# Router scores of the next graph summed over partitions on GpSimd, two steps later, in a graph layer with Strassen-Winograd products

## Chip, core and metric

The kernel runs on one core of one Trainium2 chip. The metric is the device time of one execution in microseconds (us); lower is better. PE is TensorE, DVE is VectorE, ACT is ScalarE, POOL is GpSimd, SP is the engine that issues most of the transfers. A name such as SPq is the instruction queue of that engine.

## What is computed

There are 16 graphs of 1024 nodes with 1024 features, all in float32. Each graph picks one of four expert matrices by the score of its mean row; the features are multiplied by the expert and by the adjacency matrix, a batch normalisation by expert follows, and then a residual and a layer normalisation.

```
scores = x.mean(axis=1) @ router_w + router_b
top1 = jnp.argmax(scores, axis=-1)
W = expert_w[top1]
support = jnp.einsum('bnh,bhk->bnk', x, W)
out = jnp.einsum('bnm,bmk->bnk', adj, support)
...
y = (out - m) * inv * bn_gamma[top1][:, None, :] + bn_beta[top1][:, None, :]
return jax.nn.relu(y)
...
x = _layernorm(x + _L0_gnn_ref(x, adj, ...), axis=-1)
```

## The kernel before, in words

For each graph the kernel makes two products of 1024 x 1024 matrices, which it calls runs. Run 0 makes `zT` from the rows of x and the transposed adjacency matrix, run 1 makes `out` from the chosen expert and `zT`. Each run is a Strassen-Winograd scheme of seven steps on blocks of 512, so a graph has 14 steps, numbered j = 0 to 13 (`STEPS` = 7, `ALL` = 14). A step is two pairs, u = 0 and u = 1; a pair is 24 matmuls of 128x128 by 128x512. Below, "pair (9, 1)" is step 9, u = 1. Each operand is split in a high and a low part (`s_hi`, `s_lo`, `t_hi`, `t_lo`): ACT makes the high parts, DVE the low ones, and PE takes the product of high by high, high by low and low by high, which is why there are three matmuls for each block. The buffers hold four pairs, so ACT and DVE prepare a pair two steps ahead, and they can't begin it before PE is through with the pair that used its buffer.

There are two sets of PSUM banks, `acc[0]` and `acc[1]`, and the steps take them in turn. After a step, ACT or DVE takes the sum out of its set: ACT in `evacuate`, DVE in `add_product` (after steps 1 and 5 of each run) and `add_c22`. The order on every engine is that of the code; semaphores join them. PE waits at the start of a pair for its low parts (`lo_ready`) and, at the start of most steps, for the set of banks to be free (`dve_evac`, `act_evac`).

The work of the router stands between these steps. While graph b is in its runs, GpSimd's queue sums the rows of graph b + 1 in eight transfers that add in SBUF (`sum_rows`), into `xs`, which is a quarter of `out`. In `share_out`, DVE waits for the eighth, turns and reduces the sums over the free axis, multiplies with the router's weights and leaves `shares`, 128 partitions by 8 scores. These have to be added up over the partitions. PE does it with a matmul of `shares` by a column of ones, in `score`, between the two pairs of step 9 (s = 2 of run 1), into the last bank of `acc[0]`. That bank has to be free: step 8 had written its product there, and DVE's `add_product(b, 8)` has to be through with it (`dve_evac`, the second wait in front of the matmul). In `choose`, DVE adds the bias, takes the maximum and its index. SP reads the index in `load_experts` in the next turn of the loop and loads that expert, when step 3 of the next graph has been prepared.

DVE does `share_out(b + 1)` at the end of its step 7, and `choose(b + 1)` at the end of its step 8, ahead of which comes `add_product(b, 8)`. For the first graph the same stands in run 0: `share_out(0)` after step 0, `choose(0)` after step 1, and PE's matmul between the pairs of step 2. The loops of all engines run 15 times; the second run of the last graph stands behind them, without router work for a next graph. A matmul that spreads the choices (L395) stands there at the place of the score's, behind the same wait for DVE. After the last product come the batch normalisation's factors and a pass over all graphs that is mostly transfers.

Of the kernel before, what the change touches and what calls it, by code (L numbers as in the profile page):

```python
# [9 lines left out]
ALU = mybir.AluOpType  # L10
# [23 lines left out]
def graph_layer(nc, x, adj, router_w, router_b, expert_w, bn_gamma, bn_beta, y):  # L34
# [24 lines left out]
    with ExitStack() as whole:  # L59
# [48 lines left out]
        r_b = sb("r_b", [1, SCORES])  # L108
        quadrant_sums = sb("quadrant_sums", [P, H // QUADRANT])
        shares = sb("shares", [P, SCORES])  # L110
        scores = sb("scores", [1, SCORES])
        best = sb("best", [1, 8])
        best_at = sb("best_at", [1, 8], U32)
        is_expert = sb("is_expert", [P, E, B])
# [8 lines left out]
        acc = [whole.enter_context(nc.psum_tensor(f"acc{i}", [P, HC, BANK], F32)) for i in range(2)]  # L123
        tile_ps = [acc[t // 2][:, 2 * (t % 2):2 * (t % 2) + 2, :].rearrange("p a b -> p (a b)") for t in range(4)]

        p_first_scores = acc[1][0:1, HC - 1, 0:SCORES]
        p_scores = acc[0][0:1, HC - 1, 0:SCORES]
        p_gb = acc[0][:, 0, 0:GB]
        p_choice = acc[0][:, HC - 1, 0:B]

# [77 lines left out]
        with nc.Block() as block:  # L208
# [91 lines left out]
            @block.gpsimd  # L300
            def _(pool):
                pool.memset(ones[:], 1.0).then_inc(const_ready, 1)
                pool.memset(ident[:], 0.0).then_inc(const_ready, 1)
                pool.wait_ge(const_ready, 2)
                pool.affine_select(out=ident[:], in_=ident[:], compare_op=ALU.not_equal, fill=1.0, base=0,
                                   pattern=[[-1, P]], channel_multiplier=1).then_inc(const_ready, 1)
                pool.memset(minus_half[:], -0.5).then_inc(const_ready, 1)

                def sum_rows(b, c, into, landed):

                    if landed is not None:
                        pool.wait_ge(x_summed, landed)
                        pool.sem_inc(carried, 1)
                        pool.dma_start(into, x_rows[b, c], accum_op=ALU.add).then_inc(x_summed, 16)
                    else:
                        pool.dma_start(into, x_rows[b, c]).then_inc(x_summed, 16)


                pool.wait_ge(l_in[0], 64)
                for c in range(C):  # L320
                    sum_rows(0, c, xs[:, 2 * (c % 2):2 * (c % 2) + 2, :], c // 2 * 32 if c > 1 else None)
                with pool.Fori(0, B - 1) as b:
                    pool.wait_ge(shares_ready, b + 1)
                    pool.wait_ge(out_stored[1], b * 16 + 16)
                    pool.wait_ge(squared, b * C + 1)
                    pool.sem_inc(carried, 1)
                    for c in range(C):
                        sum_rows(b + 1, c, xs[:, 0:2, :], b * 128 + (128 + 16 * c) if c else None)

                pool.wait_ge(const_ready, 4)  # L330
                for n in range(len(PARTS)):
                    pool.wait_ge(bn_var, n + 1)
                    pool.tensor_tensor(var[:], var[:], minus_half[:], ALU.pow).then_inc(bn_inverse, 1)

                def inverse(unit, n):
                    pool.wait_ge(ln_var, unit + 1)
                    pool.tensor_tensor(ln_scale[n][:], ln_var_eps[:], minus_half[:, 0, 0:TILES],  # L337
                                       ALU.pow).then_inc(ln_inverse, 1)

                for j in range(2):  # L340
                    inverse(j, j)
                with pool.Fori(0, UNITS // SLOTS) as i:
                    for s in range(SLOTS):
                        inverse(i * SLOTS + (2 + s), s)

            @block.tensor
            def _(pe):
# [9 lines left out]
                                                 stop=(close and t == 1 and n == 2), skip_group_check=True)  # L357
                    last.then_inc(pairs_done, 1)

                def no_more(s, u):  # L360
                    pass

                def run_of(b, run, before_pair):
                    for s in range(STEPS):
                        bank_set = (run + s) % 2
                        if s == 0:
                            pe.wait_ge(dve_evac, dve_evac_after(b, run, 0))
                        if s == 1:
                            pe.wait_ge(act_evac, act_evac_after(b, run, 0))
                        if s == 3:  # L370
                            pe.wait_ge(dve_evac, dve_evac_after(b, run, 1))
                        if s in (2, 4, 5, 6):
                            pe.wait_ge(act_evac, act_evac_after(b, run, {2: 1, 4: 2, 5: 3, 6: 4}[s]))
                        for u in range(2):
                            before_pair(s, u)
                            pe.wait_ge(lo_ready, splits_after(b, run * STEPS + s, u))
                            pair(bank_set, run * STEPS + s, u)

                def score(b, run, of, place):

                    def between(s, u):
                        if (s, u) == (2, 1):
                            pe.wait_ge(shares_ready, of + 1)
                            pe.wait_ge(dve_evac, dve_evac_after(b, run, 1))
                            pe.matmul(place, ones[:, 0:1], shares[:], start=True, stop=True).then_inc(scored, 1)
                        if (s, u) == (3, 0):
                            pe.wait_ge(scores_read, of + 1)
                    return between

                def spread_choice(s, u):  # L390
                    if (s, u) == (2, 1):
# [6 lines left out]
                        pe.wait_ge(bn_steps, 2)  # L398

                pe.wait_ge(const_ready, 3)  # L400
                run_of(0, 0, score(0, 0, 0, p_first_scores))
                with pe.Fori(0, B - 1) as b:
                    run_of(b, 1, score(b, 1, b + 1, p_scores))
                    run_of(b + 1, 0, no_more)
                run_of(B - 1, 1, spread_choice)

                pe.wait_ge(act_evac, act_evac_after(B, 0, 0))
# [17 lines left out]
            def _(act):  # L425
# [50 lines left out]
                def evacuate(b, j):  # L476
                    run, s = divmod(j, STEPS)
                    if s not in (0, 2, 3, 4, 6):
                        return
                    dest = out if run else zT  # L480
                    i2, j2 = {0: (0, 0), 2: (1, 0), 3: (1, 1), 4: (0, 1), 6: (0, 1)}[s]
                    if run and s != 6:
                        act.wait_ge(out_stored[2 * i2 + j2], b * 16 + 16)
                    if s == 6:
                        act.wait_ge(dve_evac, dve_evac_after(b, run, 2))
                    act.wait_ge(pairs_done, pairs_after(b, j, 1))
                    if run and s == 6:
                        act.sem_inc(carried, 1)
                        for c in range(HC):
                            last = act.activation(out[:, c, HALF:N], acc[(run + s) % 2][:, c, :], ACT.Copy,  # L490
                                                  accum_out=sums_of(b, c, 1))
                        last.then_inc(act_evac, 1)
                        return
                    act.activation(quarter(dest, i2, j2), acc[(run + s) % 2][:], ACT.Copy).then_inc(act_evac, 1)  # L494
# [103 lines left out]
            def _(dve):  # L598
# [100 lines left out]
                    dve.wait_ge(router_dve, b * 5 + 4)  # L699
                    dve.tensor_reduce(shares[:], weighted, AX_X, ALU.add).then_inc(shares_ready, 1)  # L700

                def choose(b, place):
                    dve.wait_ge(scored, b + 1)
                    dve.scalar_tensor_tensor(out=scores[:], in0=place, scalar=1.0 / N, in1=r_b[:],
                                             op0=ALU.mult, op1=ALU.add).then_inc(scores_read, 1)
                    dve.wait_ge(scores_read, b + 1)
                    dve.sem_inc(carried, 1)
                    dve.max(best[:], scores[:]).then_inc(router_dve, 1)
                    dve.wait_ge(router_dve, b * 5 + 5)
                    dve.sem_inc(carried, 1)  # L710
                    dve.max_index(best_at[:], best[:], scores[:]).then_inc(chosen, 1)
                    dve.wait_ge(chosen, b + 1)
                    dve.tensor_copy(choice[0:1, bass.ds(b, 1)], best_at[0:1, 0:1]).then_inc(choice_noted, 1)
                    dve.sem_inc(router_dve, 1)
# [4 lines left out]
                def step(b, j):  # L719

                    if j % STEPS in (1, 5):
                        add_product(b, j)
                    prepare(b, j + 2, 1)
                    if STEPS < j < STEPS + 6:
                        turn_next(b, TURNS_BEFORE[j - STEPS - 1])
                    if j % STEPS == 4:
                        add_c22(b, j // STEPS)
                    prepare(b, j + 3, 0)
                    if STEPS + 1 < j < STEPS + 5:
                        turn_next(b, TURNS_BEFORE[j - STEPS - 1] + 1)  # L730
                    if j == STEPS:
                        share_out(b + 1)
                    if j == STEPS + 1:
                        choose(b + 1, p_scores)

                for c in range(HC):
                    turn(c, adj_raw[c] if c < RAWS else adj_first[c - RAWS],
# [13 lines left out]
                for j in range(STEPS):  # L751
                    step(0, j)
                    if j == 0:
                        share_out(0)
                    if j == 1:
                        choose(0, p_first_scores)

                with dve.Fori(0, B - 1) as b:
                    for j in range(STEPS, ALL):
# [114 lines left out]
```

## Time and profile before

| | |
|---|---|
| time, median of 3 runs | 3087.85 us (3086.89 to 3088.42) |
| time of the profiled execution | 3086.24 us |
| its span, first to last instruction | 3084.6 us |
| mean granted TensorE clock | 0.934 |
| busy: PE, DVE, ACT, POOL | 86%, 78%, 54%, 6% |

The profiled execution lies 1.6 us under the median, and 1.6 us of it lie outside its span. Positions below are microseconds from the start of the span. The matmuls of the 16 graphs fill the span from 39.6 to 2586, the rest is the last pass.

### The profile page before, as it was taken

How to read it: one execution, taken by the hardware profiler on the slowest of the kernel's cores; microseconds unless marked ns; L12 is line 12 of the kernel's file. 1: busy time of each engine (PE TensorE's matmuls, PEld its weight loads, DVE VectorE, ACT ScalarE, POOL GpSimd, SP SyncE). 2: the span in 40 equal slices, each digit the busy share in tenths (PEclk: the TensorE clock that was granted, in tenths of full speed). 3: DMA queues.
4: the chain of work that ended last, by engine and by line, in shares of the span. 5: the costliest groups of instructions: out<-in, count | busy, mean ns of one | idle time of the engine just before them, and what ended most of it. 6: DMA issues, size and time to landing. Idle time of an engine off the chain costs nothing.

```text
span 3084.6 us, 36834 instructions
## 1 busy us (share of the span) xinstructions
PE 2660.0 (86%) x11811; PEld 2214.6 (72%) x11811; DVE 2408.1 (78%) x2741; ACT 1661.2 (54%) x1809; POOL 170.0 (6%) x170
## 2 busy tenths in 40 slices
PE   4899999999999999999999999999999996443332
PEld 3778787878787878787878787878787885343332
DVE  5787878787878787888788888888787874886665
ACT  2445454546454545454645464645454554776665
POOL 1101010000000000000000000000101000000000
PEclk9999999999999999999999999999999998776666
DMA  8454646464555455555555555545454525799998
GB/s 178 110 143 124 143 130 142 122 138 128 127 147 114 148 115 153 108 152 112 156 105 159 103 153 110 159 103 156 108 156 109 142 103 218 313 415 413 412 413 321
DMA packets 277980, 528.97 MB, mean 171 GB/s; under 512 B 22018, under 2 KB 87618, under 8 KB 277954
## 3 DMA queue, kind: packets, MB, share of 16 engines
q1 hardware_dynamic: 194434, 327.31, 36.2%
q0 software_dynamic: 32640, 67.12, 12.3%
q10 hardware_dynamic: 50880, 134.22, 11.7%
q8 instruction: 13, 0.21, 0.0%
q14 instruction: 13, 0.11, 0.0%
HBM read 398.56 MB, written 130.02 MB: 171 GB/s over the span
## 4 chain that ended last, share of the span: by engine, by line
PE 66%; issue 21%; DVE 9%; SPq 1%; POOL 1%; ACT 1%; DVEq 0%; DMA 0%; POOLq 0%; ACTq 0%
PE acc L355 66%; DVE s_lo L648 1%; DVE t_lo L651 1%; DVE zT L620 1%; SPq L213 1%; POOL ln_scale L337 1%; DVE out L657 1%; DVE out L689 1%; DVE quadrant_sums L692 1%; ACT s_hi L455 1%; DVE l L620 0%; DVE out L696 0%; DMA adj_first<-in_adj 0%; DVE t_sum L620 0%; DVE s_sum L620 0%
## 5 line engine op out<-in xcount | busy, mean ns | idle before, releaser
L355 PE MATMUL acc<-t_hi,s_hi 128*128 128x512 f32 x3584 | 1411.5, 394 | 42.4 <-DVE t_lo L651 42.4
L355 PE MATMUL acc<-t_lo,s_hi 128*128 128x512 f32 x3584 | 1406.6, 392 | 0.0
L355 PE MATMUL acc<-t_hi,s_lo 128*128 128x512 f32 x3584 | 1406.6, 392 | 0.0
L648 DVE TENSOR_TENSOR s_lo<-l,s_hi 128x1024 fp32r<-128x1024 f32 x384 | 469.3, 1222 | 450.6 <-ACT s_hi L455 450.6
L355 PEld LDWEIGHTS acc<-t_hi,s_hi 128*128 128x128 f32 x3584 | 681.1, 190 | 187.1 <-issue 43.4
L355 PEld LDWEIGHTS acc<-t_hi,s_lo 128*128 128x128 f32 x3584 | 679.9, 190 | 143.7
L355 PEld LDWEIGHTS acc<-t_lo,s_hi 128*128 128x128 f32 x3584 | 681.3, 190 | 141.7
L455 ACT ACTIVATE s_hi<-l 128x1024 fp32r<-128x1024 f32 x384 | 404.4, 1053 | 347.5 <-PE acc L355 347.5
L415 PE MATMUL acc<-ident,out_u 128*128 128x128 f32 x960 | 170.8, 362 | 264.4 <-ACT out_u L558 264.4
L415 PEld LDWEIGHTS acc<-ident,out_u 128*128 128x128 f32 x960 | 163.9, 196 | 271.3 <-issue 271.3
L474 ACT ACTIVATE t_hi<-zT 128x1024 fp32r<-128x1024 f32 x192 | 201.3, 1048 | 173.9 <-DVE zT L620 173.9
L474 ACT ACTIVATE t_hi<-adjT 128x1024 fp32r<-128x1024 f32 x192 | 201.8, 1051 | 115.0 <-DVE adjT L620 91.1
L651 DVE TENSOR_TENSOR t_lo<-adjT,t_hi 128x1024 fp32r<-128x1024 f32 x192 | 234.4, 1221 | 0.0
L651 DVE TENSOR_TENSOR t_lo<-zT,t_hi 128x1024 fp32r<-128x1024 f32 x192 | 234.3, 1220 | 0.0
L494 ACT ACTIVATE zT<-acc 128x2048 f32<-128x2048 f32 x80 | 150.0, 1876 | 148.8 <-PE acc L355 148.8
L558 ACT ACTIVATE out_u<-out_u,shift,scale 128x512 f32<-128x512 f32 x240 | 172.5, 801 | 92.3 <-DMA out_u<-outT_scratch 83.0
L494 ACT ACTIVATE out<-acc 128x2048 f32<-128x2048 f32 x64 | 120.6, 1884 | 186.1 <-PE acc L355 186.1
L833 DVE TENSOR_TENSOR x_u<-x_u,acc 128x1024 f32<-128x1024 f32 x120 | 145.0, 1208 | 74.2 <-DMA x_u<-in_x 56.5
L455 ACT ACTIVATE s_hi<-s_sum 128x1024 fp32r<-128x1024 f32 x64 | 68.0, 1063 | 210.7 <-DVE s_sum L620 210.7
L604 DVE STREAM_TRANSPOSE adjT<-adj_raw 128x1024 f32<-128x1024 f32 x122 | 151.2, 1240 | 15.6 <-DMA adj_raw<-in_adj 15.6
L565 ACT ACTIVATE x_u<-x_u,ln_shift,ln_scale 128x1024 f32<-128x1024 f32 x120 | 139.2, 1231 | 34.5 <-DVE ln_shift L846 34.4
L836 DVE BATCH_NORM_STATS2 ln_stats<-x_u 128x6 f32<-128x512 f32 x240 | 154.4, 685 | 4.1
(86 smaller groups left out, 1649.0 us busy)
## 6 DMA issues: line engine op xcount, KB each, us to landing
out<-in_x POOLq DMA_DIRECT2D x128, 512.0 KB, 5.5
l<-in_L_gnn_expert_w SPq DMA_DIRECT2D x64, 1024.0 KB, 5.3
adj_raw<-in_adj SPq DMA_DIRECT2D x488, 128.0 KB, 5.3
l<-in_x SPq DMA_DIRECT2D x240, 256.0 KB, 4.5
outT_scratch<-out ACTq DMA_DIRECT2D x60, 1024.0 KB, 5.3
out_u<-outT_scratch SPq DMA_DIRECT2D x30, 2048.0 KB, 25.1
x_u<-in_x SPq DMA_DIRECT2D x30, 2048.0 KB, 31.3
out_y<-x_u ACTq DMA_DIRECT2D x30, 2048.0 KB, 14.0
```

Source lines behind the costliest of these rows:

```text
L355: last = pe.matmul(acc[bank_set][:, i, :], st[q][:, t, rows], mv[q][:, t, :], start=(first and t == 0 and n == 0), stop=(close and t == 1 ...
L415: last = pe.transpose(tile_ps[t][:, c * P:(c + 1) * P], rows_of(c, t), ident[:])
L455: act.activation(s_hi[q][:], source, ACT.Copy).then_inc(hi_ready, 1)
L474: act.activation(t_hi[q][:], source, ACT.Copy).then_inc(hi_ready, 1)
L494: act.activation(quarter(dest, i2, j2), acc[(run + s) % 2][:], ACT.Copy).then_inc(act_evac, 1)
L558: last = act.activation(unit_out(c), unit_out(c), ACT.Relu, bias=shift[:, graph, c:c + 1], scale=scale[:, graph, c:c + 1])
L565: last = act.activation(rows[:, t, :], rows[:, t, :], ACT.Identity, bias=ln_shift[n][:, t:t + 1], scale=ln_scale[n][:, t:t + 1])
L604: dve.transpose(adjT[:, :, c * P:(c + 1) * P].rearrange("p c (i r) -> p c i r", r=QUADRANT), raw[:].rearrange("p i (c r) -> p c i r", r=QU ...
L648: dve.tensor_tensor(s_lo[q][:], source, s_hi[q][:].bitcast(F32), ALU.subtract).then_inc(lo_ready, 1)
L651: dve.tensor_tensor(t_lo[q][:], source, t_hi[q][:].bitcast(F32), ALU.subtract).then_inc(lo_ready, 1)
L833: dve.tensor_tensor(rows[:, t, :], rows[:, t, :], tile_ps[t], ALU.add).then_inc(tile_added, 1)
L836: last = dve.bn_stats(ln_stats[:, t, half, :], rows[:, t, half * BANK:(half + 1) * BANK])
```

## The change

GpSimd adds the shares over the partitions with one `tensor_reduce` over the partition axis, from SBUF to SBUF (`score_sums`). PE's matmul goes away, with its two waits ahead of it and the wait for `scores_read` behind it. In the loop, `share_out` moves from the end of DVE's step 7 to the end of step 9, and `choose` from the end of step 8 to the end of step 11. For the first graph only `choose` moves, from after step 1 to after step 2. Since `xs` is a quarter of `out`, ACT gets a new wait for `shares_ready` before it writes that quarter (step 11). GpSimd's wait for `shares_ready` at the head of the loop moves to the end of it, in front of the reduction.

```
-        p_first_scores = acc[1][0:1, HC - 1, 0:SCORES]
-        p_scores = acc[0][0:1, HC - 1, 0:SCORES]
...
+                def score(b):
+                    pool.wait_ge(shares_ready, b + 1)
+                    pool.sem_inc(carried, 1)
+                    pool.tensor_reduce(score_sums[:], shares[:], mybir.AxisListType.C, ALU.add).then_inc(scored, 1)
+
+                score(0)
                 with pool.Fori(0, B - 1) as b:
-                    pool.wait_ge(shares_ready, b + 1)
                     pool.wait_ge(out_stored[1], b * 16 + 16)
                     pool.wait_ge(squared, b * C + 1)
                     pool.sem_inc(carried, 1)
                     for c in range(C):
                         sum_rows(b + 1, c, xs[:, 0:2, :], b * 128 + (128 + 16 * c) if c else None)
+                    score(b + 1)
...
-                def score(b, run, of, place):
-
-                    def between(s, u):
-                        if (s, u) == (2, 1):
-                            pe.wait_ge(shares_ready, of + 1)
-                            pe.wait_ge(dve_evac, dve_evac_after(b, run, 1))
-                            pe.matmul(place, ones[:, 0:1], shares[:], start=True, stop=True).then_inc(scored, 1)
-                        if (s, u) == (3, 0):
-                            pe.wait_ge(scores_read, of + 1)
-                    return between
...
-                run_of(0, 0, score(0, 0, 0, p_first_scores))
+                run_of(0, 0)
                 with pe.Fori(0, B - 1) as b:
-                    run_of(b, 1, score(b, 1, b + 1, p_scores))
-                    run_of(b + 1, 0, no_more)
+                    run_of(b, 1)
+                    run_of(b + 1, 0)
                 run_of(B - 1, 1, spread_choice)
...
                     if run and s != 6:
                         act.wait_ge(out_stored[2 * i2 + j2], b * 16 + 16)
+                        if s == 4:
+                            act.wait_ge(shares_ready, min(b + 2, B) if isinstance(b, int) else b + 2)
...
-                    dve.scalar_tensor_tensor(out=scores[:], in0=place, scalar=1.0 / N, in1=r_b[:],
+                    dve.scalar_tensor_tensor(out=scores[:], in0=score_sums[:], scalar=1.0 / N, in1=r_b[:],
...
-                    if j == STEPS:
+                    if j == STEPS + 2:
                         share_out(b + 1)
-                    if j == STEPS + 1:
-                        choose(b + 1, p_scores)
+                    if j == STEPS + 4:
+                        choose(b + 1)
...
                     if j == 0:
                         share_out(0)
-                    if j == 1:
-                        choose(0, p_first_scores)
+                    if j == 2:
+                        choose(0)
```

The first place is on DVE, in the loop, behind the low parts of pair (10, 0). Before, the four operations of `share_out` (the STREAM_TRANSPOSE to `shares`) stand there, ahead of the four sums of `add_product(b, 8)`:

```order
L651 TENSOR_TENSOR t_lo_72<-zT,t_hi_68 128x1024
L685 ISA
L689 STREAM_TRANSPOSE out<-out 128x2x512
L691 ISA
L692 TENSOR_REDUCE quadrant_sums<-out 128x32
...
L700 TENSOR_REDUCE shares<-out 128x8
L665 ISA
L666 REGISTER_ALU
L657 ISA
L657 SCALAR_TENSOR_TENSOR out,sums<-out,acc 128x512
```

Now the first sum of `add_product(b, 8)` follows those low parts (the rows of the changed kernel have its own line numbers):

```order
L644 TENSOR_TENSOR t_lo_72<-zT,t_hi_68 128x1024
L658 ISA
L659 REGISTER_ALU
L650 ISA
L650 SCALAR_TENSOR_TENSOR out,sums<-out,acc 128x512
```

`share_out` now stands further on in the same loop, behind the third turned chunk of the next adjacency matrix and ahead of the low parts of pair (12, 1):

```order
L597 STREAM_TRANSPOSE adjT<-adj_raw_80 128x8x128
L678 ISA
L682 STREAM_TRANSPOSE out<-out 128x2x512
L684 ISA
L685 TENSOR_REDUCE quadrant_sums<-out 128x32
L688 REGISTER_ALU
L689 TENSOR_TENSOR out<-r_w,quadrant_sums 128x256
L692 REGISTER_ALU
L693 TENSOR_REDUCE shares<-out 128x8
L639 REGISTER_ALU
L641 TENSOR_TENSOR s_lo_61<-l_53,s_hi_57 128x1024
```

So the turn and the reductions of the router moved from in front of `add_product(b, 8)` to nine operations behind it.

The second place is `choose`, also on DVE. It stood between the low parts of pairs (11, 0) and (11, 1). Now it stands behind the seventh turned chunk of the adjacency matrix, ahead of `add_product(b, 12)`:

```order
L597 STREAM_TRANSPOSE adjT<-adj_raw_80 128x8x128
L696 REGISTER_ALU
L697 SCALAR_TENSOR_TENSOR scores<-score_sums,r_b 1x8
L701 MAX best<-scores 1x8
L702 REGISTER_ALU
L704 MAX_INDEX best_at<-best,scores 1x8
L706 ISA
L706 COPY choice<-best_at 1x1
L658 REGISTER_ALU
L659 REGISTER_ALU
L650 ISA
L650 SCALAR_TENSOR_TENSOR out,sums<-out,acc0 128x512
```

What moved is the whole of `choose`, and what it waits for is now GpSimd's reduction.

## Rows read from the trace of the kernel before

**Rows 1.** The page's busy tenths of PE in 40 slices of the span.
```profile
PE   4899999999999999999999999999999996443332
```

**Rows 2.** Waits of PE in total: us, times, longest us.
```profile
PE acc L385 <- DVE out L657: 51.6, 15, 3.5
```

**Rows 3.** Timeline of PE, one graph: start, duration, then the operation.
```profile
954.36 0.39 PE L355 MATMUL acc<-t_hi,s_lo 128*128 128x512 f32 x1
958.19 0.20 PE L385 MATMUL acc<-shares,ones 128*1 128x8 f32 x2 [3.44 <-DVE out L657]
...
966.51 0.39 PE L355 MATMUL acc<-t_hi,s_hi 128*128 128x512 f32 x1
...
1113.16 0.39 PE L355 MATMUL acc<-t_hi,s_lo 128*128 128x512 f32 x1
```

**Rows 4.** Two stretches of that graph: length, busy us of five engines, granted clock, DMA.
```profile
958.30:963.80 5.50, 5.50 (x15) 4.33 (x14) 5.50 (x5) 2.95 (x3) 0.00 (x0) 0.50 0.18 55
966.50:1113.30 146.80, 146.80 (x649) 121.43 (x647) 117.52 (x111) 79.97 (x86) 8.18 (x8) 1.00 0.55 137
```

**Rows 5.** Timeline of PE: the first and last of the loop's 15 score matmuls.
```profile
168.24 0.20 PE L385 MATMUL acc<-shares,ones 128*1 128x8 f32 x2 [3.49 <-DVE out L657]
...
2381.38 0.20 PE L385 MATMUL acc<-shares,ones 128*1 128x8 f32 x2 [3.44 <-DVE out L657]
```

**Rows 6.** Timeline of DVE ahead of the wait in rows 3.
```profile
952.11 1.24 DVE L689 STREAM_TRANSPOSE out<-out 128x1024 f32<-128x1024 f32 x1
...
955.62 0.68 DVE L657 SCALAR_TENSOR_TENSOR out<-out,acc 128x512 f32<-128x512 f32 x1
...
957.44 0.68 DVE L657 SCALAR_TENSOR_TENSOR out<-out,acc 128x512 f32<-128x512 f32 x1
```

**Rows 7.** Timelines of DVE and of PE at the same step of the last graph.
```profile
2534.19 0.68 DVE L657 SCALAR_TENSOR_TENSOR out<-out,acc 128x512 f32<-128x512 f32 x1
...
2536.85 0.36 PE L395 MATMUL acc<-choice,ones 1*128 1x16 f32 x2
```

**Rows 8.** Timelines of DVE and ACT, steps 9 to 11 of the graph of rows 3.
```profile
964.93 0.14 DVE L704 SCALAR_TENSOR_TENSOR scores<-acc,r_b 1x8 f32<-1x8 f32 x1
...
965.91 0.14 DVE L713 CAST choice<-best_at 1x1 uint32 x1
...
980.45 1.23 DVE L648 TENSOR_TENSOR s_lo<-l,s_hi 128x1024 fp32r<-128x1024 f32 x1 [3.68 <-ACT s_hi L455]
...
988.47 1.88 ACT L494 ACTIVATE out<-acc 128x2048 f32<-128x2048 f32 x1 [3.42 <-PE acc L355]
```

**Rows 9.** Timelines of DVE and PE from `choose`'s new place on.
```profile
1000.62 0.65 DVE L657 SCALAR_TENSOR_TENSOR out<-out,acc 128x512 f32<-128x512 f32 x1
...
1013.81 1.23 DVE L648 TENSOR_TENSOR s_lo<-l,s_hi 128x1024 fp32r<-128x1024 f32 x1 [0.50 <-ACT s_hi L455]
...
1030.85 1.23 DVE L651 TENSOR_TENSOR t_lo<-t_sum,t_hi 128x1024 fp32r<-128x1024 f32 x1
...
1037.23 0.39 PE L355 MATMUL acc<-t_hi,s_hi 128*128 128x512 f32 x1
```

**Rows 10.** Groups of POOL's instructions: count, busy us, mean ns, idle before.
```profile
L337 POOL TENSOR_TENSOR ln_scale<-ln_var_eps,minus_half 128x4 f32<-128x4 f32 x32 | 32.2, 1007 | 434.3 <-DVE ln_var_eps L844 434.3
...
L333 POOL TENSOR_TENSOR var<-var,minus_half 128x16 f32<-128x16 f32 x2 | 5.8, 2921 | 236.9 <-DVE var L799 236.9
L305 POOL TENSOR_SCALAR_AFFINE_SELECT ident<-ident 128x128 f32<-128x128 f32 x1 | 0.3, 290 | 0.2 <-POOL ident L303 0.2
```

**Rows 11.** Timelines of DVE and PE at the first graph's score matmul.
```profile
74.78 1.21 DVE L651 TENSOR_TENSOR t_lo<-t_sum,t_hi 128x1024 fp32r<-128x1024 f32 x1
...
84.16 2.28 DVE L670 TENSOR_TENSOR zT<-zT,acc 128x2048 f32<-128x2048 f32 x1
86.58 0.20 PE L385 MATMUL acc<-shares,ones 128*1 128x8 f32 x2 [13.30 <-DVE zT L670]
...
93.86 0.39 PE L355 MATMUL acc<-t_hi,s_hi 128*128 128x512 f32 x1
```

More of the change, by code:

```diff
@@ L110, in graph_layer @@
         shares = sb("shares", [P, SCORES])
-        scores = sb("scores", [1, SCORES])
+        scores, score_sums = sb("scores", [1, SCORES]), sb("score_sums", [1, SCORES])
         best = sb("best", [1, 8])
@@ L358, in pair, with run_of @@
                     last.then_inc(pairs_done, 1)
-                def no_more(s, u):
-                    pass
-                def run_of(b, run, before_pair):
+                def run_of(b, run, before_pair=None):
                     for s in range(STEPS):
@@ L374, in run_of @@
                         for u in range(2):
-                            before_pair(s, u)
+                            if before_pair is not None:
+                                before_pair(s, u)
                             pe.wait_ge(lo_ready, splits_after(b, run * STEPS + s, u))
                             pair(bank_set, run * STEPS + s, u)
-                def score(b, run, of, place):
-                    def between(s, u):
-                        if (s, u) == (2, 1):
-                            pe.wait_ge(shares_ready, of + 1)
-                            pe.wait_ge(dve_evac, dve_evac_after(b, run, 1))
-                            pe.matmul(place, ones[:, 0:1], shares[:], start=True, stop=True).then_inc(scored, 1)
-                        if (s, u) == (3, 0):
-                            pe.wait_ge(scores_read, of + 1)
-                    return between
                 def spread_choice(s, u):
@@ L700, in share_out, with choose @@
                     dve.tensor_reduce(shares[:], weighted, AX_X, ALU.add).then_inc(shares_ready, 1)
-                def choose(b, place):
+                def choose(b):
                     dve.wait_ge(scored, b + 1)
-                    dve.scalar_tensor_tensor(out=scores[:], in0=place, scalar=1.0 / N, in1=r_b[:],
+                    dve.scalar_tensor_tensor(out=scores[:], in0=score_sums[:], scalar=1.0 / N, in1=r_b[:],
                                              op0=ALU.mult, op1=ALU.add).then_inc(scores_read, 1)
```

## The prediction, made before the changed kernel ran

> **What bounds the kernel now.** I read the page first, then PE's waits, then PE's timeline. The slices of the page [rows 1] show PE at nine tenths or more until the products end, so what is saved there has to be PE's own time, and the last pass only moves forward with it. The list of waits names one repeated wait in that part: 15 times, 51.6 us in all, the score matmul stands behind DVE's `add_product` [rows 2]. In the timeline of one graph, the last matmul ahead of it starts at 954.36 and the score matmul at 958.19, after 3.44 us of idleness [rows 3]. Nothing else interrupts the graph: from 966.51 to 1113.16 stand 27 pairs, 648 matmuls, so 647 intervals of 0.2267 us [rows 3], at a granted clock of 1.00; but behind the wait 5.5 us pass at 0.50, the lower of the two levels, 1.2 GHz in place of 2.4 [rows 4]. The wait is therefore paid twice, once as idleness and once as slow matmuls.
>
> Why DVE is late stands in its own timeline [rows 6]: `share_out` runs from 952.11, and the four sums that PE waits for only from 955.62 to 957.44 + 0.68 = 958.12. PE was ready at 954.75 (954.36 + 0.39). The last graph is the control that the kernel carries with it: no `share_out` there, the sums start at 2534.19, four of about 0.6 us, and PE's small matmul behind the same wait goes ahead without a wait of its own [rows 7].
>
> **What goes away.** The loss of a whole graph is measured best from matmul to matmul, because the slow part differs from graph to graph. The first and the last of the loop's score matmuls start at 168.24 and 2381.38 [rows 5]: 2213.14 us for 14 graphs, 158.08 us each. A graph without a stall has 28 pairs of 24 matmuls, 672 x 0.2267 = 152.32 us. So 5.76 us are lost per graph: 3.60 of idleness (958.19 - 954.36 less one interval), and the remaining 2.16 by the score matmul (0.20 for its two passes) and the lower clock (so about 2.0). The change takes away all three: no instruction is left on PE between the pairs (9, 0) and (9, 1), so no wait, and no idleness to lower the clock. 15 x 5.76 = 86.4 us.
>
> PE still asks for the same `dve_evac` at the start of step 10. That is one pair, 24 x 0.2267 = 5.44 us, after 954.59, at 960.03. Even DVE's old order had the sums done by 958.12. With `share_out` out of the way they start at 952.11 and are done at 952.11 + 2.50 = 954.61. Either half of the change alone, the matmul's removal or the later `share_out`, would remove the wait by this reckoning; together there are 5.4 us of room.
>
> The first graph: PE waits 13.30 us and begins the pair (3, 0) at 93.86 [rows 11]. In the changed kernel pair (2, 1) needs its low parts only, done at 74.78 + 1.21 = 75.99, and runs until about 81.6. Step 3 then waits for the same sum of `zT`, done at 84.16 + 2.28 = 86.44 (nothing ahead of it on DVE moved), so pair (3, 0) starts at 86.6 instead of 93.86. Of these 7.3 us I give back what the clock costs after the new idleness of 5 us, as it cost before: 93.86 - 86.58 - 0.20 - 5.44 = 1.6 us, the score matmul's 0.20 and a full-speed pair being taken off. Gain 5.6 us.
>
> **What is moved, and what hides it.** `share_out` (952.11 to 955.62, 3.5 us) comes to stand before the low parts of pair (12, 1). There DVE has been idle for 3.68 us up to 980.45, waiting for ACT [rows 8]. It fits in that gap, from 976.77 to 980.3, on the old clock of rows 8. Were it late, the next to suffer would be ACT's new wait, ahead of the evacuation that starts at 988.47 [rows 8], with 8 us of room. `choose` costs 966.05 - 964.93 = 1.12 us of DVE [rows 8]. It moves to just ahead of 1000.62 [rows 9], a stretch in which DVE has next to no idleness: 0.50 us ahead of 1013.81, and nothing more before the low parts of pair (2, 1) of the next graph, done at 1030.85 + 1.23 = 1032.08. PE starts that pair at 1037.23: 5.15 us of room, the narrowest of the graph. Of it `choose` takes 1.12 - 0.50 = 0.6 and leaves 4.5. So `choose` costs nothing either, unless it has to wait. Queued behind it on DVE are `add_product(b, 12)` and all low parts of the next graph, for which PE waits. SP reads the choice only when step 3 of the next graph is prepared, later than any of this. GpSimd's own queue has the next graph's sums behind the reduction; they wait for ACT's squares of a later step anyway.
>
> **The reduction on GpSimd.** Its room is from `shares`, at 980.3 on the old clock, to `choose` at 1000.6: 20.3 us, and with DVE's 4.5 us of room behind, 24.8 us before PE would notice. The trace has no reduction over partitions. The nearest in size are GpSimd's powers, 1.007 us for 128x4 and 2.921 us for 128x16 [rows 10]: 0.16 us per column, 1.65 us for the 128x8 of `shares`. From below, the reduction could be as short as the 0.29 us of the affine select over 128x128 [rows 10]. From above: if it took one such operation for each of the 128 partitions, 128 x 0.29 = 37 us. I take 1.65, because that row's operands have the size of these. The lower end changes nothing, the upper end is a rival below.
>
> On this the Trainium skill has a price. Its page GPSIMD Engine Reference, section 3.2 (Cross-partition — where GPSIMD wins), gives 247,699 ns for a `tensor_reduce` along the partition axis at [128, 2048]. Spread over its columns that would be an estimate of 1 us for 8 columns, and the sum would be the same as mine; taken as mostly a fixed price it would speak against the change. No row here shows either.
>
> **The sum.** 86.4 + 5.6 = 92.0 us off, nothing on the path added. From the profiled execution's 3086.24 that is 2994.2; the median of the runs lies 1.6 higher, so 2996.
>
> **The rivals.**
>
> *The reduction takes the place of the wait.* A partition at a time, 37 us: `choose` holds DVE, and PE stands still for 37 - 24.8 = 12.2 us in each of 15 graphs, and the first has even less room; 16 x 12.2 = 195, so 2996 + 195 = 3191. It decides from about 24.8 + 92 / 15 = 30.9 us on; below 24.8 it doesn't show at all. For it speaks that a sum over partitions goes across what every other instruction keeps apart, and that the trace has no such row; against it, that GpSimd's rows are near 1 to 3 us at this size. Chance 0.07.
>
> *The clock doesn't stay up.* The longest stretch at 1.00 in the profile is one graph long, some 147 us [rows 4]; the changed kernel has one of 2400 us. If the lower clock comes back once per graph without idleness, 15 x 2.0 = 30 us are given back: 3026. Against it: every stretch at 0.50 in the loop follows the wait. Chance 0.08.
>
> *The wait only moves.* If what held DVE's sums were something else than `share_out`, or the wait came back at step 10, the time would be the old one, 3088. The last graph speaks against that [rows 7]. Chance 0.02.
>
> *My forecast*, the wait gone and everything moved hidden: 0.83. Its own range is from 2986, where also the first graph's wait vanishes as a whole (13.3 idle, 0.2 and 1.6: 15.1 instead of 5.6), to 3010, where something of a microsecond per graph is left over at the narrow pair (2, 1). To leave out no more than 2 in 10 the range reaches to the clock's case: 2985 to 3026. Faster by over 0.2% (6 us, about what a measurement of this kernel can tell from none): 0.83 + 0.08 + a part of the first rival, where the reduction lies between 24.8 and 30.9 us, 0.01: 0.92. Within 0.2%: 0.02. Slower: 0.06.
>
> **What would show it.** In the changed kernel's profile PE's waits should not name `add_product` in the loop, PE's matmuls should follow each other at 0.2267 us across steps 9 and 10, and a graph should take 152.3 us from any pair to the same pair of the next. The granted clock should be 1.00 over a whole graph. DVE should show `share_out` where it had 3.68 us of idleness, and `choose` without a wait for GpSimd. One GpSimd instruction per graph should be there, its duration well under 20 us. PE's first wait should be two short ones, ending near 86.6. I would be wrong if DVE waits for `scored` by several microseconds, if PE waits for `t_lo` of pair (2, 1), or if stretches of 0.50 are seen without idleness before them.

## The result, and the profile after

| | before | after |
|---|---|---|
| median of 4 runs | 3087.37 us | 2993.68 us (2993.03 to 2994.23) |
| ratio, 95% interval | | 0.9696 (0.9679 to 0.9713) |
| profiled execution | 3086.24 us | 2994.22 us |
| its span | 3084.6 us | 2992.5 us |

The change makes the kernel 3% faster. The forecast was 2996 for the median, 2994.2 for the profiled execution.

On the page of the changed kernel the busy tenths of PE are these (before: [rows 1]):

```profile
PE   4999999999999999999999999999999994443333
```

The waits of PE in the changed kernel (us in all, times, longest) no longer name `add_product`, as [rows 2] did. What is left belongs to the last pass (L406) and to the first graph (L359):

```profile
PE acc L406 <- ACT out_u L551: 257.0, 30, 13.4
PE acc L359 <- DVE t_lo L644: 45.6, 4, 38.9
PE acc L406 <- ACT out L551: 28.2, 1, 28.2
PE acc L359 <- DVE zT L663: 4.7, 1, 4.7
PE acc L406 <- DVE x_last L826: 1.3, 1, 1.3
```

In PE's timeline of the graph that answers to [rows 3], the pair (9, 1) follows the last matmul of (9, 0) after one interval. The next two rows are the first matmuls of pair (10, 0) in this graph and in the next:

```profile
920.75 0.39 PE L359 MATMUL acc<-t_hi,s_lo 128*128 128x512 f32 x1
920.97 0.39 PE L359 MATMUL acc<-t_hi,s_hi 128*128 128x512 f32 x1
...
926.41 0.39 PE L359 MATMUL acc<-t_hi,s_hi 128*128 128x512 f32 x1
...
1078.73 0.39 PE L359 MATMUL acc<-t_hi,s_hi 128*128 128x512 f32 x1
```

1078.73 - 926.41 = 152.32 us: a graph is 672 intervals of 0.2267 us and nothing else. The windows view over almost all of the products (columns as in [rows 4]) shows PE busy for the whole of 2340 us at a granted clock of 1.00:

```profile
100.00:2440.00 2340.00, 2340.00 (x10325) 1937.62 (x10324) 1971.64 (x2016) 1270.75 (x1359) 149.81 (x132) 1.00 0.56 137
```

DVE's timeline of the same graph shows the first and the last of the four sums of `add_product(b, 8)`, then `share_out` from its first to its last operation (there are twelve operations between the sums and it, not nine), the first of the low parts of pair (12, 1), and the first operation of `choose`:

```profile
918.50 0.68 DVE L650 SCALAR_TENSOR_TENSOR out<-out,acc 128x512 f32<-128x512 f32 x1
...
920.32 0.68 DVE L650 SCALAR_TENSOR_TENSOR out<-out,acc 128x512 f32<-128x512 f32 x1
...
936.59 1.20 DVE L682 STREAM_TRANSPOSE out<-out 128x1024 f32<-128x1024 f32 x1
...
939.77 0.42 DVE L693 TENSOR_REDUCE shares<-out 128x8 f32<-128x256 f32 x1
940.35 1.23 DVE L641 TENSOR_TENSOR s_lo<-l,s_hi 128x1024 fp32r<-128x1024 f32 x1 [0.16 <-ACT s_hi L446]
...
960.52 0.11 DVE L697 SCALAR_TENSOR_TENSOR scores<-score_sums,r_b 1x8 f32<-1x8 f32 x1
```

The sums are done at 921.00, just as the pair (9, 1) starts (920.97) and 5.4 us ahead of step 10 (926.41). `share_out` fills what was a wait of 3.68 us for ACT [rows 8]; 0.16 us of it remain. `choose` begins without a wait, 20.3 us after the shares. The reduction is one GpSimd instruction per graph, of 1.92 us on average (columns as in [rows 10]):

```profile
L323 POOL CROSS_LANE_REDUCE score_sums<-shares 128x8 f32<-128x8 f32 x16 | 30.7, 1921 | 545.1 <-DVE shares L693 545.1
```

At the first graph PE has two shorter waits instead of the one of [rows 11], ahead of pair (2, 1) and of pair (3, 0):

```profile
75.69 0.50 PE L359 MATMUL acc<-t_hi,s_hi 128*128 128x512 f32 x1 [2.75 <-DVE t_lo L644]
...
86.15 0.80 PE L359 MATMUL acc<-t_hi,s_hi 128*128 128x512 f32 x1 [4.72 <-DVE zT L663]
```

### The profile page after: what moved, and what is told of

It reads as the page before. It is cut to its first block, busy times and chain, and to the rows that moved or that the text cites. A ratio compares the mean times of both kernels' runs of the same rounds, so it can differ in the third digit from the quotient of the medians.

```text
span 2992.5 us, 36784 instructions
## 1 busy us (share of the span) xinstructions
PE 2633.5 (88%) x11779; PEld 2203.3 (74%) x11779; DVE 2408.5 (80%) x2741; ACT 1661.2 (56%) x1809; POOL 201.0 (7%) x186
## 4 chain that ended last, share of the span: by engine, by line
PE 80%; issue 14%; DVE 2%; SPq 1%; POOL 1%; ACT 0%; DMA 0%; POOLq 0%; DVEq 0%
PE acc L359 80%; SPq L211 1%; POOL ln_scale L341 1%; DMA adj_first<-in_adj 0%; DVE l L613 0%; POOL var L337 0%; DVE s_lo L641 0%; DVE t_lo L644 0%; ACT out L551 0%; DVE ln_stats L829 0%; ACT x_u L558 0%; DVE x_last L826 0%; DVE adjT L613 0%; ACT out L483 0%; DVE bn_scratch L800 0%
## 5 line engine op out<-in xcount | busy, mean ns | idle before, releaser
L359 PE MATMUL acc<-t_hi,s_hi 128*128 128x512 f32 x3584 | 1396.9, 390 | 50.3 <-DVE t_lo L644 45.6
L359 PE MATMUL acc<-t_lo,s_hi 128*128 128x512 f32 x3584 | 1396.0, 389 | 0.0
L359 PE MATMUL acc<-t_hi,s_lo 128*128 128x512 f32 x3584 | 1395.8, 389 | 0.0
L359 PEld LDWEIGHTS acc<-t_hi,s_hi 128*128 128x128 f32 x3584 | 673.9, 188 | 192.1 <-issue 43.8
L359 PEld LDWEIGHTS acc<-t_hi,s_lo 128*128 128x128 f32 x3584 | 673.7, 188 | 140.2
L359 PEld LDWEIGHTS acc<-t_lo,s_hi 128*128 128x128 f32 x3584 | 673.8, 188 | 139.8
L406 PE MATMUL acc<-ident,out_u 128*128 128x128 f32 x960 | 179.2, 374 | 257.0 <-ACT out_u L551 257.0
L406 PEld LDWEIGHTS acc<-ident,out_u 128*128 128x128 f32 x960 | 172.2, 203 | 263.9 <-issue 263.9
L312 POOL DMA_DIRECT2D out<-in_x x111 | 118.3, 1075 | 604.2 <-DMA out<-in_x 577.5
```

What stands on the lines that cost most here:

```text
L359: last = pe.matmul(acc[bank_set][:, i, :], st[q][:, t, rows], mv[q][:, t, :], start=(first and t == 0 and n == 0), stop=(close and t == 1 ...
L406: last = pe.transpose(tile_ps[t][:, c * P:(c + 1) * P], rows_of(c, t), ident[:])
```

## The experiments

Medians of before in the same comparisons are 3086.7 to 3087.1 us.

**Later, with the sum still on PE.** The kernel before, with the router's work later in the loop and the matmul between the pairs of step 11. It reads what `share_out` leaves, so it has to move with it. It writes its eight scores over a part of the sum to which step 12 goes on adding, so `out` lacks that part; the work is the same.

```
-                    run_of(b, 1, score(b, 1, b + 1, p_scores))
+                    run_of(b, 1, late_score(b))
...
+                        if (s, u) == (4, 1):
+                            pe.wait_ge(shares_ready, b + 2)
+                            pe.wait_ge(act_evac, act_evac_after(b, 1, 3))
+                            pe.matmul(p_scores, ones[:, 0:1], shares[:], start=True, stop=True).then_inc(scored, 1)
+                        if (s, u) == (5, 0):
+                            pe.wait_ge(scores_read, b + 2)
...
+                    if j == STEPS + 3:
+                        choose(b + 1, p_scores)
...
-                    if j == STEPS:
+                    if j == STEPS + 2:
                         share_out(b + 1)
```

> In the kernel before, only share_out and choose of the loop are moved later; the sum over partitions stays a matmul on TensorE, now between the pairs of step 11, and GpSimd does nothing new. The first graph is as before. Theory (PE's wait comes from share_out standing ahead of add_product on DVE): the wait and the slow clock behind it go, the matmul itself costs 0.2 to 0.5 us per graph, the first graph's 5.6 us are not gained: 3002 to 3009 us, and a graph takes 152.5 to 152.9 us. Rival (the matmul on PE and its waits are the cost, wherever they stand): about 3070 to 3090 us, with a PE wait of some microseconds at step 11.

3005.37 us, ratio 0.9735 (0.972 to 0.975). PE's timeline around a score matmul, and the first and the last of the loop's 15:

```profile
186.85 0.20 PE L396 MATMUL acc<-shares,ones 128*1 128x8 f32 x2
...
949.90 0.39 PE L355 MATMUL acc<-t_hi,s_lo 128*128 128x512 f32 x1
950.22 0.20 PE L396 MATMUL acc<-shares,ones 128*1 128x8 f32 x2
950.34 0.50 PE L355 MATMUL acc<-t_hi,s_hi 128*128 128x512 f32 x1
...
2324.28 0.20 PE L396 MATMUL acc<-shares,ones 128*1 128x8 f32 x2
```

(2324.28 - 186.85) / 14 = 152.67 us per graph: the matmul with its waits satisfied costs 0.35 us. The theory's range held. So the matmul as such was never the cost, and this half of the change alone brings 81 of the 93 us. The other 12 are 15 x 0.35 = 5 and the first graph, which is untouched here. At its new place the matmul no longer stands behind `add_product`, so this run can't tell whether it was the sooner sums or the other place that took the wait away; the next two runs look at that.

**The reduction alone.** The changed kernel, with `share_out` and `choose` back at their old places:

```
-                    if j == STEPS + 2:
+                    if j == STEPS:
                         share_out(b + 1)
-                    if j == STEPS + 4:
+                    if j == STEPS + 1:
                         choose(b + 1)
```

(and `choose(0)` back after step 1).

> In the changed kernel share_out and choose go back to the places that they had in the kernel before; the sum over partitions stays on GpSimd. Theory (PE needs DVE's sums only 5.44 us later, at step 10, once no matmul asks for them): the sums are done some 3.5 us after the pair (9, 1) starts, 1.9 us ahead of step 10, so PE waits nowhere in the loop: 2993 to 2996 us, a graph in 152.3 us, and the later places are worth nothing by themselves. Rival (share_out ahead of add_product still holds PE, at step 10): PE waits for add_product 1 to 3 us per graph, with the lower clock behind it: 3010 to 3060 us.

2993.30 us, ratio 0.9698 (0.9683 to 0.9712): the same as the whole change. `add_product` is late as ever on DVE. Here are its first and last sum, and PE's first matmul of step 10:

```profile
921.29 0.68 DVE L650 SCALAR_TENSOR_TENSOR out<-out,acc 128x512 f32<-128x512 f32 x1
...
923.11 0.68 DVE L650 SCALAR_TENSOR_TENSOR out<-out,acc 128x512 f32<-128x512 f32 x1
...
925.66 0.39 PE L359 MATMUL acc<-t_hi,s_hi 128*128 128x512 f32 x1
```

They end at 923.11 + 0.68 = 923.79, 1.87 us ahead of PE. The two steps of delay are worth nothing in time once PE doesn't ask for the sums at the pair (9, 1).

**The sums 3.4 us later still.** The same kernel, with `add_product(b, 8)` behind the low parts of pair (10, 1):

```
-                    if j % STEPS in (1, 5):
+                    if j % STEPS in (1, 5) and j != STEPS + 1:
                         add_product(b, j)
                     prepare(b, j + 2, 1)
+                    if j == STEPS + 1:
+                        add_product(b, j)
```

> The kernel with the reduction on GpSimd and the old places of share_out and choose, in which add_product(b, 8) is now also put behind the low parts of pair (10, 1) on DVE, three operations of 1.14 us. Theory (with the matmul gone, PE asks for these sums only at step 10, and there were 1.9 us left): they end 3.4 us later, 1.5 us after PE gets there, so PE waits 1.5 us per graph at step 10, named after add_product, short enough for the clock to stay up: 2993.3 + 15 x 1.5 to 1.7, 3014 to 3020 us. Rival (other waits hide it, the sums have more room than reckoned): 2993 to 2996 us.

3021.39 us, ratio 0.9786 (0.977 to 0.9803), 28.1 us over the kernel that it starts from, a little more than expected. PE's first matmul of step 10, and the last one ahead of it:

```profile
780.80 0.39 PE L359 MATMUL acc<-t_hi,s_lo 128*128 128x512 f32 x1
782.79 0.49 PE L359 MATMUL acc<-t_hi,s_hi 128*128 128x512 f32 x1 [1.60 <-DVE out L650]
```

The wait comes back where it was said to, 1.60 us per graph; from start to start it costs 782.79 - 780.80 - 0.23 = 1.76, and the rest of 28.1 / 15 = 1.87 is in the first matmuls behind it. So the room at step 10 is real and about 1.9 us; the whole change widens it to 5.4.

**PE kept busy in the wait.** The kernel before, with 15 matmuls by zeros ahead of the wait for `add_product`, which add nothing to the sums:

```
+        FILL = 15
...
+                            if not isinstance(of, int):
+                                pe.wait_ge(lo_ready, splits_after(b, run * STEPS + s, u))
+                                for _ in range(FILL):
+                                    pe.matmul(acc[(run + s) % 2][:, 0, :].rearrange("p (a b) -> p a b", b=32), s_hi[(2 * (run * STEPS + s) + u) % 4][:, 0, 0:P], zeros[:].unsqueeze(1).to_broadcast([P, HALF // 32, 32]),
+                                              start=False, stop=False, skip_group_check=True)
                             pe.wait_ge(shares_ready, of + 1)
                             pe.wait_ge(dve_evac, dve_evac_after(b, run, 1))
```

> The kernel before, with 15 more matmuls by zeros (128 rows by 512, summed into banks of the running step, so nothing changes in the result) on PE in each of the loop's 15 waits, ahead of the wait for add_product. The wait's length stays, PE is busy in it. Theory (5.76 us per graph are 3.6 of wait and 2.0 of the lower clock that follows idleness): only the clock's part goes: 15 x 2.0 = 30 us, 3055 to 3061 us, granted clock 1.00 behind the wait, and a graph in 156.0 to 156.3 us. Rival (the clock falls for another reason): 3083 to 3095 us, with stretches at 0.50 as before.

3081.33 us, ratio 0.9982 (0.9973 to 0.9992). Neither range held. The windows of the added matmuls and of the pair (9, 1) behind them (columns as in [rows 4]) show that the first half of the theory is right: with PE busy through the wait, the granted clock stays at 1.00 (it was 0.50 in [rows 4]).

```profile
952.97:956.60 3.63, 3.63 (x16) 2.63 (x14) 3.56 (x12) 0.00 (x0) 0.00 (x0) 1.00 0.00 0
956.80:962.30 5.50, 5.50 (x26) 4.40 (x24) 5.50 (x6) 2.96 (x3) 0.00 (x0) 1.00 0.18 60
```

But PE's waits have a new row:

```profile
PE acc L358 <- DVE scores L712: 18.2, 15, 1.3
```

PE's timeline shows the place, the first matmul of step 10:

```profile
963.72 0.49 PE L358 MATMUL acc<-t_hi,s_hi 128*128 128x512 f32 x1 [1.21 <-DVE scores L712]
```

That is the wait for `scores_read`: PE may not write into the bank until DVE has read the scores. In the kernel before, the slow pair (9, 1) took so long that this second wait was over when it ended. With a full-speed pair PE meets it, and 1.21 us of what the clock gave back are lost there. The loss per graph hardly changes ((3086.74 - 3081.33) / 15 = 0.36 us less).

**A longer reduction.** The changed kernel, with 9, 13 and 19 more reductions of the same shares ahead of the one that counts, each waiting for the one before:

```
+                    for k in range(13):
+                        pool.tensor_reduce(score_spare[:], shares[:], mybir.AxisListType.C, ALU.add).then_inc(spare_done, 1)
+                        pool.wait_ge(spare_done, b * 13 + (k + 1))
+                        pool.sem_inc(carried, 1)
```

> The changed kernel, with nine more reductions of the same shares on GpSimd, one after the other, ahead of the one that counts: ten of 2.2 us with 0.1 to 0.2 between, 23 to 24 us in all. Theory (20.3 us of room until choose, 4.5 more until PE would notice): choose waits some 3 us on DVE in each graph, and PE does not wait in the loop; the first graph has only 13.8 us of room and may lose a few microseconds: 2993 to 3001 us. Rival (any delay of choose reaches PE): 15 x 3 = 45 us, 3035 to 3045 us.

> The same with thirteen more reductions, 32 to 33 us in all. Theory: choose waits some 12 us, of which 4.5 are hidden; PE waits 7 to 8 us per graph, first at pair (2, 1) of the next graph, and the clock falls behind that wait by another 2 us: 15 x 9 to 10 and 10 to 15 for the first graph, 3130 to 3170 us. Rival (there is more room than reckoned, as waits further on take it up): under 3030 us. Rival (two-input DVE operations wait while GpSimd reads): DVE's low parts beside the reductions take clearly longer than 1.22 us each.

> The changed kernel with nineteen more reductions ahead of the one that counts. The kernel with thirteen more took 1.49 us and 0.17 between for each, so twenty take about 33 us. Theory (20.3 us of room until choose, 4.5 more on DVE behind it): choose waits some 12.5 us, PE stands 8 us per graph, first at pair (2, 1) of the next graph, and the clock falls behind that by 2 us: 15 x 8 to 10, and some 10 for the first graph: 3110 to 3160 us. Rival (waits of DVE and ACT further on take it up, as with fourteen): under 3020 us.

Ten: 2994.09 us (0.9699, 0.9682 to 0.9715). That is in the expected range, but it says nothing on the rival, as `choose` doesn't wait in the loop there (its list of waits has one, of 2.5 us). Fourteen: 2993.34 us (0.9696, 0.968 to 0.9712), where 3130 to 3170 was expected: the repeats are shorter than I had reckoned, 1.49 us on average with 0.15 between, so fourteen of them are some 22.7 us and not 32. GpSimd's group of the repeats in that kernel:

```profile
L325 POOL CROSS_LANE_REDUCE score_spare<-shares 128x8 f32<-128x8 f32 x208 | 309.3, 1487 | 472.4 <-DVE shares L698 440.6 <-POOL score_spare L325 31.8
```

And DVE's wait for the result, from its list of waits:

```profile
DVE scores L702 <- POOL score_sums L328: 45.3, 16, 8.9
```

`choose` waits (45.3 - 8.9) / 15 = 2.4 us per graph and PE doesn't notice, so at this size the test bears out the room of 20.3 us and some cover behind it, but not its end. The rival on DVE is not seen either: beside the fourteen reductions of one graph (483.07 to 505.69) DVE's eight low parts take 1.21 to 1.25 us each. Twenty settle where the cover ends: 3105.09 us, ratio 1.0057 (1.004 to 1.0074), 0.6% slower than the kernel before. PE's waits name `add_product` again:

```profile
PE acc L364 <- DVE out L655: 70.6, 15, 4.7
```

In the timelines of one graph, DVE waits for the scores, the four sums of `add_product(b, 12)` come behind, and PE stands ahead of the next graph's first pair:

```profile
530.44 0.39 PE L364 MATMUL acc<-t_hi,s_lo 128*128 128x512 f32 x1
531.50 0.15 DVE L702 SCALAR_TENSOR_TENSOR scores<-score_sums,r_b 1x8 f32<-1x8 f32 x1 [10.16 <-POOL score_sums L328]
532.87 0.69 DVE L655 SCALAR_TENSOR_TENSOR out<-out,acc 128x512 f32<-128x512 f32 x1 [0.27 <-issue]
...
535.52 0.79 PE L364 MATMUL acc<-t_hi,s_hi 128*128 128x512 f32 x1 [4.69 <-DVE out L655]
```

Of the 10.16 us that `choose` is late, PE loses 4.85 (535.52 - 530.44 less one interval): the cover behind `choose` is 5.3 us. The time is under the expected range, since these twenty took 20.3 + 10.2 = 30.5 us and not 33. The window behind that wait, and PE's first matmul of run 1 in the first and in the last graph, give the rest of the loss:

```profile
535.50:541.00 5.50, 5.48 (x13) 4.32 (x14) 5.50 (x6) 4.13 (x10) 0.00 (x0) 0.50 0.84 311
...
135.86 0.39 PE L364 MATMUL acc<-t_hi,s_hi 128*128 128x512 f32 x1
...
2529.29 0.39 PE L364 MATMUL acc<-t_hi,s_hi 128*128 128x512 f32 x1
```

(2529.29 - 135.86) / 15 = 159.56 us per graph, 7.24 more than 152.32: some 4.8 of wait and 2.4 at the lower clock behind it (0.50). That is 108.6 of the 111.4 us by which this kernel is over the changed one; the first graph loses the rest.

**The first graph.** The changed kernel, with `share_out(0)` after step 1 instead of step 0:

```
-                    if j == 0:
+                    if j == 1:
                         share_out(0)
```

> The changed kernel, with the first graph's share_out one step later (after step 1, behind add_product(0, 1)). Theory: the remaining wait of PE ahead of step 3 of the first graph (4.72 us, with some 2.3 us of lower clock behind it) comes from share_out ahead of the sum of zT, as in the loop before; the sum is done 4.8 us earlier, and PE goes on at once: 7 us less, 2986 to 2988 us. Rival (the start is set by the low parts, so what is gained at step 3 is lost at the next pairs): 2991 to 2994 us, the same within the noise.

2988.07 us, ratio 0.9679 (0.9666 to 0.9692), 5.6 us less than the changed kernel, just outside the range. DVE's sum of `zT` and PE's change from pair (2, 1) to pair (3, 0):

```profile
79.36 2.28 DVE L663 TENSOR_TENSOR zT<-zT,acc 128x2048 f32<-128x2048 f32 x1
...
82.70 0.39 PE L359 MATMUL acc<-t_hi,s_lo 128*128 128x512 f32 x1
82.93 0.39 PE L359 MATMUL acc<-t_hi,s_hi 128*128 128x512 f32 x1
```

The sum ends at 81.64, before PE asks, and the wait of 4.72 us is gone, with the lower clock behind it. The expected 7 us left out that the lower clock can come behind the wait ahead of pair (2, 1) instead:

```profile
76.01 0.80 PE L359 MATMUL acc<-t_hi,s_hi 128*128 128x512 f32 x1 [2.73 <-DVE t_lo L644]
```

From 75.90 to 81.50 the granted clock is 0.73 in this profile, and the pair takes 82.93 - 76.01 = 6.92 us, 1.5 more than 5.44. In the changed kernel's profile the clock stays at 1.00 behind nearly the same wait (2.75 us). One profile of each doesn't show whether the edit is the cause. This is the fastest of all versions: 2988 us.

## Why the prediction was right

**The bound and the wait.** Right. PE's time is the kernel's time while the products last, and the 15 waits were the only loss in the loop: a graph takes 152.32 us now, and nothing is given back in it. The 5.76 us per graph were taken from 14 graphs. PE's first matmuls of run 1 in the first and in the last graph of the kernel before take in all 15 waits:

```profile
137.38 0.39 PE L355 MATMUL acc<-t_hi,s_hi 128*128 128x512 f32 x1
...
2509.47 0.39 PE L355 MATMUL acc<-t_hi,s_hi 128*128 128x512 f32 x1
```

(2509.47 - 137.38) / 15 = 158.14 us, 5.82 lost per graph, so the loop gave 87.3 us and not 86.4.

**"Either half of the change alone would remove the wait."** Shown for the matmul's removal: without it, DVE's late sums have 1.9 us of room, which the kernel with the sums put back further used up. For the later `share_out` it is shown only together with the matmul at another place, where it costs 0.35 us; the one can't be had without the other, as the matmul reads what `share_out` leaves.

**The parts of the 5.76 us.** The sum was right, the split was not a list of independent gains. I counted 2.0 us for the lower clock. By itself that part is worth 0.36 us, mostly because a second wait, for `scores_read`, lay hidden under the slow matmuls. I had not named it among the waits that the change removes. The forecast didn't suffer, as the change takes that wait away too.

**What hides the moved work.** `share_out` fits into DVE's gap with 0.16 us left, `choose` finds its result without waiting. Of the places behind `choose`, I named pair (2, 1) as the narrowest, with 4.5 us of room. The changed kernel bears that out. Its low parts there are done at 992.77:

```profile
991.55 1.22 DVE L644 TENSOR_TENSOR t_lo<-t_sum,t_hi 128x1024 fp32r<-128x1024 f32 x1
```

PE starts that pair 13 pairs after 926.41, at 997.13, 4.4 us later. But I had not named the start of the next graph, where PE waits for `add_product(b, 12)`, with 5.3 us. It comes earlier in time, so with twenty reductions PE stopped there; what it lost there gave pair (2, 1) its room back, and PE did not wait at that pair.

**The reduction.** 1.65 us were estimated from GpSimd's powers; 1.92 us were measured, 1.11 to 2.20. The rival that ends slower was priced right as a mechanism: room until `choose` 20.3 us, and about 31 us of reduction as the point from which the change would not have paid. At 30.5 us it cost 18 us, so the point lies lower, near 30.5 - 18 / 15 = 29.3 (an estimate). The rival reckoned with the wait alone; a graph lost 7.24 us there, 2.4 of it at the lower clock behind the wait.

On this price the Trainium skill (GPSIMD Engine Reference, section 3.2, Cross-partition — where GPSIMD wins) has 247,699 ns for [128, 2048]. The shortest measured time for 8 columns, 1.11 us, agrees with that figure spread over its columns, an estimate of 1 us; a mostly fixed price is excluded.

**The first graph.** The pair (3, 0) was forecast to start at 86.6 and starts at 86.15 with the whole program 0.6 us ahead at its first matmul (38.94, before 39.56); the second wait was forecast at 5 us and is 4.72. The clock behind it was sized too low. PE's first matmul of pair (3, 1):

```profile
94.10 0.39 PE L359 MATMUL acc<-t_hi,s_hi 128*128 128x512 f32 x1
```

The pair (3, 0) takes 94.10 - 86.15 = 7.95 us, 2.5 more than 5.44, where 1.6 were to be given back. Counted from the first matmul, pair (3, 1) starts (93.86 + 5.44 - 39.56) - (94.10 - 38.94) = 4.6 us earlier, and 5.6 were forecast. So the forecast's agreement to a tenth of a microsecond is luck: the loop gave 0.9 us more than its term and the first graph 1.0 less.

**The clock's rival.** It did not come true: 2340 us without idleness stay at 1.00.

## What to carry to other kernels

When an in-order engine waits for a result that it needs only for the bookkeeping of one small instruction, look where it will ask for the same thing next: taking the small instruction off the engine can be worth the whole wait, and here the work behind it needed no reordering. A slow stretch behind a wait can hide a second wait, so the parts of a loss, read off one timeline, add up for a change that removes both and not for one that removes only one. For a result that is wanted much later, a slow but idle engine is as good as a fast one, as long as its time stays under the room that the reader's place leaves.

## What the runs showed of the hardware

In the changed kernel the reduction over the partitions takes about 1.1 us in 4 of 16 cases and about 2.2 us in the other 12. In its timelines the long one starts just behind an operation of DVE with two inputs from SBUF; the short one in the loop starts just ahead of it:

```profile
940.37 2.19 POOL L323 CROSS_LANE_REDUCE score_sums<-shares 128x8 f32<-128x8 f32 x1 [33.42 <-DVE shares L693]
...
788.03 1.11 POOL L323 CROSS_LANE_REDUCE score_sums<-shares 128x8 f32<-128x8 f32 x1 [33.73 <-DVE shares L693]
788.04 1.26 DVE L641 TENSOR_TENSOR s_lo<-l,s_hi 128x1024 fp32r<-128x1024 f32 x1 [0.18 <-ACT s_hi L446]
```

The first began 0.02 us after DVE's low part of 940.35 (shown above) and took 1.08 us longer, about the length of that operation; the second began 0.01 us ahead of DVE's, and cost DVE 0.03 us. Two experiments moved the reduction, and their rows agree. In "The reduction alone" it runs beside the sums of `add_product`, which have one input in PSUM (`acc`), and all 16 take 1.11 to 1.12 us. In "The sums 3.4 us later still" it starts 0.26 us behind a two-input operation, and 15 of 16 take 1.93 to 1.94 us, so 0.82 longer. One graph of each:

```profile
921.56 1.11 POOL L323 CROSS_LANE_REDUCE score_sums<-shares 128x8 f32<-128x8 f32 x1 [15.76 <-DVE shares L693]
...
776.66 1.22 DVE L613 TENSOR_TENSOR zT<-zT 128x1024 f32<-128x1024 f32 x1
776.92 1.93 POOL L323 CROSS_LANE_REDUCE score_sums<-shares 128x8 f32<-128x8 f32 x1 [18.53 <-DVE shares L693]
```

The Trainium skill (SBUF — State Buffer, Who interferes with whom) says that a DVE instruction with two inputs from SBUF contends with a GpSimd instruction that reads SBUF. GpSimd's side of that agrees with these rows; a cost of that size on DVE's side is not seen in them. These runs moved the reduction for other reasons, and none varied this alone, so the cause is borne out and not shown.
